# Late rows of probabilities: GpSimd divides the first 1024 columns, VectorE the rest

**Trace summary.** One profiled execution on the slowest core, in us unless ns is written; L12 is line 12 of the kernel. 1 busy time (PEld: TensorE's weight loads), 2 busy tenths in 40 slices (PEclk: granted clock), 3 DMA queues, 4 the chain that ended last, 5 costly groups with the idle time before them and its releaser, 6 DMA issues.

```text
span 2493.7 us, 36785 instructions; the slowest of 8 cores (2474.0 to 2493.7 us)
## 1 busy us (share of the span) xinstructions
PE 2352.8 (94%) x11456; PEld 1105.0 (44%) x11456; DVE 1525.8 (61%) x2645; ACT 744.7 (30%) x1449; POOL 407.4 (16%) x633
## 2 busy tenths in 40 slices
PE   6867798999999999799999999999999999999998
PEld 2334443454555554344444444444444444444443
DVE  2478456888888883467763332388787777603344
ACT  3468413665666650014441000021212212100000
POOL 5767400000000001011110100011111111110000
PEclk9889899999999999899999999999999999999999
DMA  9989994999999997949997898849986566676677
GB/s 162 171 176 162 175 280 126 174 162 153 169 158 175 156 153 166 220 102 168 170 193 154 162 160 180 169 59 173 164 147 88 87 88 88 105 151 143 144 163 200
DMA packets 460174, 386.32 MB, mean 155 GB/s; under 512 B 334416, under 2 KB 354896, under 8 KB 456912
## 3 DMA queue, kind: packets, MB, share of 16 engines
q0 software_dynamic: 67152, 167.34, 44.9%
q1 hardware_dynamic: 392832, 216.63, 39.2%
HBM read 397.59 MB, written 69.21 MB: 187 GB/s over the span
## 4 chain that ended last, share of the span: by engine, by line
PE 78%; DMA 8%; DVE 5%; issue 4%; ACT 2%; POOL 2%; SPq 1%; DVEq 0%; ACTq 0%; POOLq 0%
PE SC L1236 8%; PE SA L1236 8%; PE SA L1291 6%; PE SC L1291 6%; PE SB L1291 6%; PE SD L1291 6%; PE SB L1236 6%; PE SD L1236 6%; PE SD L1175 6%; PE SC L1175 3%; PE SC L1104 3%; DMA PTo<-PGo 2%; PE SA L1058 2%; DVE nmx L1637 2%; DMA dwo<-wo 1%
## 5 line engine op out<-in xcount | busy, mean ns | idle before, releaser
L1637 DVE TENSOR_REDUCE nmx<-SA 128x1 f32<-128x1024 f32 (+1 forms) x176 | 181.9, 1037 | 54.8 <-PE SA L1058 32.5
L1410 ACT ACTIVATE P<-SA,nmx 128x1024 bf16<-128x1024 f32 x128 | 142.5, 1113 | 158.2 <-DVE nmx L1637 148.1
L1575 ACT COPY zt<-SA 128x512 f32<-128x512 f32 x8 | 4.7, 585 | 466.6 <-PE SA L1291 461.8
L1637 DVE TENSOR_REDUCE nmx<-SB 128x1 f32<-128x384 f32 (+7 forms) x176 | 132.3, 758 | 17.9 <-PE SB L1064 16.9
L1708 DVE TENSOR_SCALAR dw<-dw 128x2048 bf16<-128x2048 bf16 x40 | 27.6, 691 | 185.5 <-DMA dw<-wd 185.5
L1175 PE MATMUL SD<-yT,gw 128*128 128x512 f16 x512 | 132.6, 385 | 1.0 <-DMA yT<-y1b 1.0
L1175 PE MATMUL SD<-yT,uw 128*128 128x512 f16 x512 | 129.9, 379 | 0.0
L962 POOL DMA_DIRECT2D a_0a<-wg x128 | 68.0, 533 | 371.2 <-PE SA L1236 196.8
L1708 DVE TENSOR_SCALAR dwf<-dwf 128x2048 bf16<-128x2048 bf16 x43 | 29.5, 691 | 151.5 <-DMA dwf<-wd 151.5
L1236 PE MATMUL SA<-yT,a_0a 128*128 128x512 f16 x512 | 120.9, 379 | 0.6 <-DVE zt L1770 0.6
L1236 PE MATMUL SC<-yT,a_1a 128*128 128x512 f16 x512 | 120.9, 379 | 0.3 <-DVE zt L1770 0.3
(11 more groups left out here) (283 smaller groups left out, 4792.1 us busy)
## 6 DMA issues: line engine op xcount, KB each, us to landing
a_0a<-wg POOLq DMA_DIRECT2D x128, 256.0 KB, 6.1
a_1a<-wu POOLq DMA_DIRECT2D x128, 256.0 KB, 6.2
dwf<-wd POOLq DMA_DIRECT2D x43, 512.0 KB, 8.6
dw<-wd POOLq DMA_DIRECT2D x40, 512.0 KB, 10.0
z_d<-zy SPq DMA_DIRECT2D x72, 256.0 KB, 5.5
rl<-z_d SPq DMA_DIRECT2D x72, 256.0 KB, 7.8
zy<-y_d SPq DMA_DIRECT2D x64, 256.0 KB, 11.6
gw<-wg POOLq DMA_DIRECT2D x24, 512.0 KB, 6.8
```

What stands on the lines that cost most here:

```text
L1410: s.activation(probs(h, i)[:, k0:k1], score_bank(st)[:, 0:k1 - k0], AF.Exp, bias=nmx[:, g % 4, c, i % 4:i % 4 + 1], accum_out=lsum[:, g % ...
L1637: v.tensor_reduce(nmx[:, g % 4, c, i % 4:i % 4 + 1], score_bank(st)[:, 0:k1 - k0], AX.X, ALU.max, negate=True).then_inc(vM, 1)
```

**Timings so far.**

- time, median of 3 runs: 2500.86 us (2497.49 to 2515.23)
- the profiled execution's own time: 2495.28 us
- its span, slowest core (core 4): 2493.7 us
- spans of the eight cores: 2474.0 to 2493.7 us
- granted TensorE clock, mean by core: 0.98 to 0.984
- busy share: TensorE / VectorE / ScalarE / GpSimd: 94% / 61% / 30% / 16%

**Reference program.**

```python
score = (q_nope @ k_nope.T + q_rope @ k_rope.T)   # per head, 2048 x 2048
score = where(causal, score, -inf)
attn = softmax(score / sqrt(128), axis=-1)
out = attn @ v                                    # v = c_kv @ W_uv[h]
x = layernorm(x + concat(out) @ W_o)
gate = silu(x @ Wg.T); up = x @ Wu.T              # 5632 hidden units
x = layernorm(x + (gate * up) @ Wd.T)             # W = (wq - 128) * scale
```

**Change tried.** In the late stage GpSimd multiplies the first 1024 columns of each row by their factor, and VectorE only the rest. A new semaphore `gM` counts GpSimd's part: the transpose of a row waits for both, and VectorE waits for `gM` before it overwrites a slot of the factors. GpSimd places its part in its own order of steps, after the loads of the step. GpSimd's form has a second multiplication by 1.0, as in its early divisions.

```diff
@@ sync engine, row_transposes(g)
                     q.wait_ge(gN, 4 * g + i % 4 + 1)
+                    q.wait_ge(gM, 4 * (g - NG0) + i % 4 + 1)
@@ GpSimd
+            def divide_first(gi, r):
+
+                i = 4 * group_at(gi)[1] + r
+                g.wait_ge(vG, gi + 1)
+                g.tensor_scalar(P1[i][:, 0:1024], P1[i][:, 0:1024],
+                                nrm[:, gi % 4, 0, r:r + 1], 1.0,
+                                ALU.mult, ALU.mult).then_inc(gM, 1)
+
             for s in range(NS0, END1 + 1):
                 for u in units_ended(s):
                     loads_after(u)
+                for gi in range(NG0, NG):
+                    if 0 <= s - LAST[gi] - FACT - 1 < 4:
+                        divide_first(gi, s - LAST[gi] - FACT - 1)
@@ VectorE, factors(g)
                 v.wait_ge(vF, b + 5)
+                if g >= NG0 + 4:
+                    v.wait_ge(gM, 4 * (g - NG0 - 3))
@@ VectorE, divide_row(gi, r)
                 v.wait_ge(vG, gi + 1)
-                for c in range(2):
-                    k0, k1 = chunk_keys(i, c)
-                    n = v.tensor_scalar(P1[i][:, k0:k1], P1[i][:, k0:k1],
-                                        nrm[:, gi % 4, c, r:r + 1], None, ALU.mult)
-                n.then_inc(gN, 1)
+                k0, k1 = chunk_keys(i, 1)
+                v.tensor_scalar(P1[i][:, k0:k1], P1[i][:, k0:k1],
+                                nrm[:, gi % 4, 1, r:r + 1], None, ALU.mult
+                                ).then_inc(gN, 1)
```

More of the change, by code:

```diff
@@ L463, in build_program @@
         gA, gN, aU, vQ = sem("gA"), sem("gN"), sem("aU"), sem("vQ")
+        gM = sem("gM")
         vT, vK, vR = sem("vT"), sem("vK"), sem("vR")
```

**Forecast.** The prediction took TensorE to bound the late stage, with 11.6 us of waits for exponentials to win; about 5 us of them were to go, 2501 - 5 = 2496 us, range 2484 to 2515.

**After the run.** Change in run time: +0.98%.

The kernel after the change takes 2529.78 us (median of 10 runs) against 2501.98 us (10 runs of the kernel before, same series). The ratio is 1.0098, 95% interval 1.0078 to 1.0118: slower by 1%, some 25 us. Executions in which one die's cores ran at a lower clock are left out of every ratio here, but not out of the medians.

What follows compares the result with a forecast made beforehand.

Steps and rivals of the forecast that it cites:

- TensorE is the bound, and 11.6 us of waiting is all there is to win: Late stage: TensorE is busy 60.49 and 60.63 of 62 us; its waits for exponentials, 11.6 us, are all the change can win.
- GpSimd's price: Late-stage divisions moved to GpSimd: an estimated 1.12 us per 1024 columns, 143 us in all, 18 us per stretch, which fits.
- The values follow 13 steps behind, so slower divisions hold nobody up: Late stage: a group's values follow 13 steps, some 25 us, behind its last score, so slower GpSimd divisions delay nobody.
- VectorE's queue ahead of the maxima shrinks and about 5 us go: Late stage: less VectorE work queues ahead of the row maxima, so about 5 of TensorE's 11.6 us of waits go.
- the 61 us: Work taken off VectorE in the late stage: 128 divisions of 1024 columns at 0.476 us each, 7.6 us per stretch.
- the side case: GpSimd and VectorE block each other in SBUF on the same row, maxima come late: about 2535 us; slower by over 1%: 0.10.
- 82 us more: Extra VectorE time if each remaining division waits for a GpSimd one: 128 x (1.12 - 0.476) us, which fills VectorE.

**Why the prediction was wrong.**

**The main cause.** VectorE stands still in its instructions between SBUF tiles (divisions and weight subtractions) while GpSimd divides. After the change the 128 divisions left to VectorE took 88.0 us where the same sizes had taken 46.4 us; 15 of them lasted over 1.2 us, up to 3.86 us and 35.9 us in all, because GpSimd ran up to four divisions of 1.1 us back to back. Such a gap is longer than the two score banks can bridge: the next row maximum is late, then the exponentials, and TensorE waited 35.8 us for them on the slowest core in place of 12.5 us (7.6 us of it in two waits behind late transposes), and the late stage grew by 23.6 us in the mean of the cores, by 17 to 20 us on the two where hardly a transpose was late. With the same work on the same engines, but GpSimd starting its part of a row only after VectorE's, the ratio to the kernel before was 1.0007 (0.9978 to 1.0035) in place of 1.0098, and the waits fell to 13.4 us, although the rows were ready later.

The Trainium skill, page "SBUF — State Buffer", section "Who interferes with whom", says that GpSimd and VectorE share a pair of SBUF ports under an exclusive lock, taken by VectorE's instructions in its two-port modes, and against a reading GpSimd instruction also by those with two SBUF inputs, but never by a `tensor_reduce`. The traces agree: divisions and weight subtractions stood still, the form with two SBUF inputs too (up to 4.21 us), and the row maxima kept their 1.22 us. The page has the second one blocked until the first finishes. Here the measurement goes further, since a VectorE instruction waited through a whole row of GpSimd instructions, four in one case and eight in another (this one with GpSimd dividing whole rows).

**TensorE is the bound, and 11.6 us of waiting is all there is to win: right, as far as the runs show.** With GpSimd dividing whole rows in a spaced order, VectorE had some 97 us less to divide, and the kernel took as long as before (ratio 1.0013, interval 0.9977 to 1.005); the five cores without late transposes had a stage 2 to 6 us under the mean of before.

**GpSimd's price, an estimated 1.12 us for 1024 columns, 143 us in all: right.** It took 1145 ns each, 145.2 us, and that fitted beside its other work.

**"The values follow 13 steps behind, so slower divisions hold nobody up": right in the main.** Delaying GpSimd's part further removed the loss. But ScalarE needs the tiles of a row back for new exponentials, which this step left out. On four of eight cores it waited 10.9 to 13.1 us for transposes, and their stage was 7 to 12 us longer than on the two cores with under 3 us of such waits; on the slowest core TensorE waited 7.6 us behind such waits. With whole rows on GpSimd in the spaced order, three of eight cores lost time so. That the change made these transposes late isn't shown.

**"VectorE's queue ahead of the maxima shrinks and about 5 us go": this step failed.** It took the 61 us off VectorE's work as a gain, and left what GpSimd's work does to the rest in the side case. In busy time it was 50 us, since the two divisions of a row had overlapped. Some 47 us of that came back as standstill, so VectorE's busy time stayed the same, 1525.5 us against 1525.8, and TensorE's waits for exponentials didn't fall by 5 us but grew by 23 us.

**The side case, blocking in SBUF and 2535 us: the right mechanism, with too small a chance, and 5 us off the measured 2529.8.** Its term was mis-sized and its path was another: it had every division wait for one GpSimd division, 82 us more, until VectorE is full. The sum was wrong in itself, too: it took 0.476 us for a remaining division, where they average 0.36 us before the change, and 82 us more with 61 us less don't fill an engine that is busy 53 of 62 us. Nothing led from it to 34 us of loss, so that the figure came close is luck. Measured were about 42 us on the divisions, in few long pieces, with VectorE no fuller than before. Long pieces, not the sum, cost the time. With GpSimd dividing whole rows back to back VectorE was busy 40 us less than before, but one subtraction lasted 7.28 us and held up a maximum, TensorE waited 5.45 us behind it, and the kernel was 0.76% slower; with the rows spaced the subtractions took 1.6 us at most and the loss was gone.

**What stays open.** The stage explains 23.6 of about 25 us. The profiled cores also took 6.6 us more after it, with a scatter of 10 us and more among cores; no run isolated that. Nor did a run isolate why some cores' transposes were late, or what the clock cost (last point below).

**What to carry to other kernels.**

Before giving elementwise work to GpSimd, look at what VectorE runs on SBUF in the same stretch, not at how much free time GpSimd has: the work taken off came back as standstill of the rest. If the two must share a stage, space GpSimd's instructions by a wait on VectorE's own progress, so that they fall beside its instructions that read PSUM and never in a row. Judge a standstill by its longest piece ahead of the next maximum, against what the buffers bridge: with GpSimd's part behind VectorE's, pieces of under 1 us, some 24 us in all, cost nothing that could be measured; in the changed kernel pieces of up to 3.5 us, some 47 us in all with the small ones, cost most of the 25 us; and a subtraction that lasted 8.99 us, behind the last maximum, cost TensorE a wait of only 1.2 us.

**What was not expected of the hardware.**

- A VectorE instruction that meets a queue of GpSimd instructions gets in only when all have run: 0.38 us became 3.84 us beside four, 0.68 us became 8.99 us beside eight. In the last case its record starts 0.31 us ahead of the first of the eight, so an early start didn't spare it.
- The blocking is lopsided here. In the changed kernel GpSimd's divisions had a median of 1110 ns and a longest of 1760 ns, while VectorE's went up to 3858 ns.
- TensorE's clock, kernel after: in the ten microseconds from 632 us, in which TensorE idled 4.88 us at a stretch, the mean granted clock was 0.83, so part of them at 1.2 GHz; in the ten before and the ten after it was 1.00 (2.4 GHz). So this wait cost something behind it too. On the slowest core the same 11456 matmuls kept TensorE busy for 2364.1 us, against 2352.8 us in the kernel before and 2353.2 us with GpSimd's part behind VectorE's. So some of the loss may be matmuls at the lower clock; no run isolated it.
